# A two-layer cross-attention kernel: one step laid out anew on four engines

## The chip, the core and the metric

The kernel runs on one core of a Trainium2 chip. The core has five engines that run their own instruction streams and meet through semaphores: TensorE (PE, matmuls; PEld is its weight load), VectorE (DVE), ScalarE (ACT), GpSimd (POOL) and SyncE (SP, which here only issues transfers). TensorE writes into eight PSUM banks, from which VectorE and ScalarE carry results out. The metric is the device time of one execution in microseconds (us).

## What is computed

Eight tiles of 128 tokens by 128 features (`x`) and as many of context go through two layers, in full float32. The weights are 128x512 and the attention has 8 heads of 64.

```python
def _L0_xattn_ref(x, context, Wq1, Wk1, Wv1, Wq2, Wk2, Wv2, alpha_attn, Wout, bout):
    q1, k1, v1 = (_split_heads(x @ W) for W in (Wq1, Wk1, Wv1))
    q2, k2, v2 = (_split_heads(context @ W) for W in (Wq2, Wk2, Wv2))
    attn1 = softmax(q2 @ k1.T * SCALE); out1 = attn1 @ v1
    attn2 = softmax(q1 @ k2.T * SCALE); out2 = attn2 @ v2
    alpha = sigmoid(alpha_attn)
    return (out1 * alpha + out2 * (1 - alpha)) @ Wout + bout
...
x = x + _L0_xattn_ref(_layernorm(x), ctx_1024, ...)
x = x + _L0_ffn_ref(_layernorm(x), Wg, We, be)        # top-1 gate, capacity 128
x = x + _L1_xattn_ref(_layernorm(x), ctx_1024, Wq, Wk, Wv, Wo, bo)   # softmax(q k.T) v
x = x + _L1_ffn_ref(_layernorm(x), router_w, W1, b1, W2, b2)         # top-1 of 8 experts
```

(The block is a shortened paraphrase of the reference.)

## The kernel before, in words

A step k handles three tiles at once, each at another stage. Tile nA = k+1 is in the first layer's attention: its two score sets are called **d1** (q2 with k1) and **d2** (q1 with k2). Tile nB = k is in the first layer's gate (h_b, y, the choice of an expert, x2, h_2) and then in the scores **dl** of the second layer's attention (ql with kl). Tile nC = k-1 weighs its dl, is joined into x3, normalised (h_c) and stored. Steps 0 and 1 are written out, steps 2 to 6 are a loop, step 7 is written out, and then comes a tail with the second layer's experts.

The order on every engine is written by hand in a function `step(k, b, c, nxt)` per engine, where b and c say that a tile nB and nC is there and nxt that another tile follows. Each engine takes its instructions strictly in that order, so an instruction that waits for a semaphore holds up all behind it.

The way of one score set: TensorE's `scores` writes 16 matmuls into the banks s_even and s_odd. VectorE's `lowest` takes row minima. ScalarE's `exp_half` makes four exponentials for each half into `probs`. VectorE's `divide` multiplies a half by alpha over its sum. TensorE turns the half into t_even or t_odd (`turn_half`, `turn_probs`). ScalarE (`turned`; VectorE's `turned_odd` for the odd half of dl) copies it to `probs_t`. TensorE's `weigh` multiplies it with v1, v2 or vl into o_a or o_b, ScalarE copies that out, and `join_heads` multiplies it with the output weight into m0. The three score sets share the banks s_even and s_odd, t_even and t_odd, and the tiles `probs` and `probs_t`.

Projections go into two banks, m0 and m1: `project` (four matmuls into 128x512, transposed results: q1, k1, q2, k2, ql, kl) and `project_rows` (one matmul of 512 columns: v1, v2, vl). A bank must be carried out before its next user writes it. vl is copied to `vl_next` by ScalarE, and GpSimd's `move_vl` copies that to `vl` when the old `vl` has been weighed (`ob_mm`). `turn_next` turns the next tile's context and normalised x into t_odd, and VectorE copies both to `xc_t`. GpSimd's `rstd` takes the root for each normalisation.

What the prediction calls "the root" is `rstd`, "the gate" is `gate_choice` and `gate_result`, "statistics" is `stats`, "the normalisation" is `normed`.

## Time and profile before

| | us |
|---|---|
| median of 3 runs (lowest, highest) | 264.22 (263.73, 267.14) |
| the profiled execution's own time | 264.94 |
| its span, first to last instruction | 263.2 |
| TensorE busy (share of the span) | 226.4 (86%) |
| VectorE busy | 177.3 (67%) |
| ScalarE busy | 139.4 (53%) |
| GpSimd busy | 75.8 (29%) |

The mean granted clock of TensorE is 0.971 of full speed. "Busy" of TensorE is the time in which at least one matmul is in the pipe, and matmuls overlap: what a group of matmuls costs is read from the start of the group to the start of the next one. A row of the timeline gives the start, the duration of the merged piece, engine, line, operation, what is written from what (buffer numbers left out: q1 and q2 both read "q"), the shape, the count, and in brackets how long the engine was idle before and who released it. In the timeline a projection into 128x512 is a row x8 (each float32 matmul leaves two records) and half a turn a row x4.

### The profile page before, as it was taken

Reading aid. Unit: us, or ns where it says so; the run is one execution under the profiler, and the core shown is the slowest. Engines: PE = TensorE matmul, PEld = TensorE weight load, DVE = VectorE, ACT = ScalarE, POOL = GpSimd, SP = SyncE. Lnnn points to the kernel's source line nnn. Section 1 sums busy time; section 2 is a strip of 40 time slices with the busy share of each in tenths; the row PEclk is TensorE's granted clock in tenths of the full one; section 3 lists DMA queues with packets and bytes.
Section 4 is the critical chain, followed back from the end, with each engine's and each line's share of the span. In section 5 each row is a group of like instructions: output and inputs, shape, how many; then the busy total and the mean of one; then the engine's idle time right before and its main releaser. Section 6 shows DMA issues by size and latency. Waiting matters only on the chain.

```text
span 263.2 us, 5882 instructions
## 1 busy us (share of the span) xinstructions
PE 226.4 (86%) x1962; PEld 177.7 (68%) x1962; DVE 177.3 (67%) x524; ACT 139.4 (53%) x570; POOL 75.8 (29%) x171
## 2 busy tenths in 40 slices
PE   6797878999899999989999998999977985969970
PEld 2675765976687587668777875976754564948860
DVE  2265588788779878886987788688754888413320
ACT  1158066756557674666765466666673733015530
POOL 4010123023511502350252235023315220175453
PEclk9989999999999999999999999999999997799996
DMA  5960030011003000200300030000000000053000
GB/s 142 356 193 2 0 102 2 0 39 64 24 1 100 0 20 22 78 20 0 100 0 20 3 97 20 0 2 1 20 2 19 2 2 21 23 159 82 16 29 25
DMA packets 13952, 11.90 MB, mean 45 GB/s; under 512 B 1445, under 2 KB 11352, under 8 KB 13936
## 3 DMA queue, kind: packets, MB, share of 16 engines
q1 hardware_dynamic: 12816, 9.90, 12.6%
q0 software_dynamic: 752, 1.64, 2.2%
q10 hardware_dynamic: 368, 0.16, 0.3%
q8 instruction: 9, 0.15, 0.2%
q14 instruction: 7, 0.06, 0.1%
HBM read 9.66 MB, written 2.15 MB: 45 GB/s over the span
## 4 chain that ended last, share of the span: by engine, by line
issue 31%; PE 28%; DVE 16%; POOL 11%; ACT 8%; DMA 4%; POOLq 1%; DVEq 0%; ACTq 0%
PE m L931 7%; DVE low L643 3%; PE t_even L1312 3%; PE m L935 3%; ACT probs L479 3%; POOL rstd L347 3%; DMA alpha<-_L_xattn_alpha_attn_dram 2%; PE s_even L1155 2%; PE m L978 2%; PE s_even L943 2%; PE o_a L967 2%; DMA xg<-rows_dram,g_idx 1%; POOL rstd_n L347 1%; PE o_b L967 1%; POOL ht_all L403 1%
## 5 line engine op out<-in xcount | busy, mean ns | idle before, releaser
L485 ACT COPY probs_t<-t_even 128x512 f32<-128x512 f32 x24 | 14.1, 588 | 42.1 <-PE t_even L949 42.1
L479 ACT ACTIVATE probs<-s_even,low 128x128 f32<-128x128 f32 x96 | 34.3, 380 | 1.1 <-DVE low L643 1.1
L479 ACT ACTIVATE probs<-s_odd,low 128x128 f32<-128x128 f32 x96 | 34.4, 393 | 0.0
L931 PE MATMUL m<-xc_t,wk 128*128 128x128 f32 x192 | 26.9, 285 | 0.0
L650 DVE SCALAR_TENSOR_TENSOR probs<-probs,alpha,rsum 128x512 f32<-128x512 f32 x32 | 25.4, 795 | 1.1
L935 PE MATMUL m<-wv,xc_t 128*128 128x512 f32 x48 | 25.3, 611 | 0.3 <-ACT q L471 0.3
L931 PEld LDWEIGHTS m<-xc_t,wk 128*128 128x128 f32 x192 | 24.5, 200 | 0.2 <-issue 0.2
L479 ACT ACTIVATION_READ_ACCUMULATOR probs<-s_odd,low 128x1 f32 x96 | 22.4, 233 | 0.0
L345 POOL TENSOR_TENSOR rstd_b<-mv_b,eps_col 128x1 f32<-128x1 f32 x8 | 1.5, 190 | 69.4 <-DVE mv_b L627 69.4
L479 ACT ACTIVATION_READ_ACCUMULATOR probs<-s_even,low 128x1 f32 x96 | 20.9, 218 | 0.0
L943 PE MATMUL s_even<-k,q 64*128 64x128 f32 x128 | 18.5, 285 | 2.2 <-DVE k L635 1.6
L931 PE MATMUL m<-xc_t,wq 128*128 128x128 f32 x128 | 19.6, 301 | 0.2 <-DVE xc_t L635 0.2
L967 PEld LDWEIGHTS o_a<-probs_t,v 128*64 128x64 f32 x256 | 13.9, 136 | 8.2 <-issue 8.0
L643 DVE TENSOR_REDUCE low<-s_even 128x4 f32<-128x512 f32 x24 | 16.4, 683 | 4.3 <-PE s_odd L943 4.3
L931 PEld LDWEIGHTS m<-xc_t,wq 128*128 128x128 f32 x128 | 17.5, 211 | 2.3 <-issue 1.4
L943 PE MATMUL s_odd<-k,q 64*128 64x128 f32 x128 | 18.6, 286 | 0.0
L943 PEld LDWEIGHTS s_even<-k,q 64*128 64x128 f32 x128 | 15.4, 187 | 4.2 <-ACT q L471 1.7
L967 PE MATMUL o_a<-probs_t,v 128*64 128x128 f32 x256 | 17.5, 278 | 0.5
L949 PE MATMUL t_odd<-ident,probs 128*128 128x128 f32 x96 | 14.8, 277 | 3.5 <-DVE probs L650 3.4
L643 DVE TENSOR_REDUCE low<-s_odd 128x4 f32<-128x512 f32 x24 | 16.3, 679 | 0.0
L949 PE MATMUL t_even<-ident,probs 128*128 128x128 f32 x96 | 15.3, 282 | 0.3 <-DVE probs L650 0.2
L943 PEld LDWEIGHTS s_odd<-k,q 64*128 64x128 f32 x128 | 15.4, 187 | 0.0
(247 smaller groups left out, 538.8 us busy)
## 6 DMA issues: line engine op xcount, KB each, us to landing
w<-in_L_ffn_W_dram SPq DMA_DIRECT2D x16, 256.0 KB, 3.0
rows_dram<-rows_all SPq DMA_DIRECT2D x8, 128.0 KB, 1.7
wq<-in_L_xattn_Wq_dram SPq DMA_DIRECT2D x3, 256.0 KB, 5.0
wk<-in_L_xattn_Wk_dram SPq DMA_DIRECT2D x3, 256.0 KB, 6.3
wv<-in_L_xattn_Wv_dram SPq DMA_DIRECT2D x3, 256.0 KB, 6.5
x_in<-in_x_dram SPq DMA_DIRECT2D x8, 64.0 KB, 1.8
out_dram<-acc SPq DMA_DIRECT2D x2, 256.0 KB, 2.5
ctx_in<-in_ctx_dram SPq DMA_DIRECT2D x7, 64.0 KB, 1.9
```

The costliest lines, as they stand in the source:

```text
L347: nc.gpsimd.tensor_tensor(r[:, 1:2], r[:, 0:1], minus_half[:, :], ALU.pow).then_inc(r_s, 1)
L479: last = nc.scalar.activation(probs[:, par, c, :], chunks(s_bank[par])[:, c, :], ACT.Exp, bias=low[:, par, c:c + 1], scale=-1.0, accum_out ...
L485: nc.scalar.copy(probs_t[:, par, :, :], chunks(t_bank[par])).then_inc(tsb[par], 1)
L643: V.tensor_reduce(low[:, par, :], chunks(s_bank[par]), AX.X, ALU.min).then_inc(low_s, 1)
L650: V.scalar_tensor_tensor(out=probs[:, par, :, :], in0=probs[:, par, :, :], scalar=by, in1=rsum[:, par, :].unsqueeze(2).broadcast_to([P, C, ...
L931: last = mm(chunks(bank)[:, c, :], w[:, c * P:(c + 1) * P], src, start=True, stop=True)
L935: mm(bank[:, :], src, w[:, :], start=True, stop=True).then_inc(done, 1)
L943: last = mm(chunks(s_bank[par])[:, c, :], q[rows, c, :], kk[rows, c, :], start=True, stop=True)
L949: last = turn(chunks(t_bank[par])[:, c, :], probs[:, par, c, :], ident[:, :])
L967: last = mm(chunks(bank)[par * DH:(par + 1) * DH, c, :], v[:, 2 * c + par, :], probs_t[:, par, c, :], start=(fresh and c == 0), stop=(done ...
L978: last = mm(bank[:, 0:D], att_t[:, c, :], w[:, c, :], start=(c == 0), stop=(c == C - 1))
L1312: last = mm(t_even[:, 0:CAP1], w2[:, e, c, :], hid[:, e % 2, c, :], start=(c == 0), stop=(c == FC - 1))
```

## The change

Nothing is computed otherwise, and outside the steps only the first projections are written out and two loads of weights change places. Inside the step:

- The two projection banks get a fixed sequence of users: m0 takes v1, vl, x3's join, ql, q2, x1's join; m1 takes q1, k2, v2, kl, k1. Before, m0 took k2, x3's join, vl, q2, x1's join (in the loop) and m1 took q1, v1, v2, ql, kl, k1.
- The two halves of a turn are no longer one behind the other: the even half of dl comes ahead of the d1 scores, the odd half after k2; v2 and x3's join stand between the halves of d1.
- kl and ql, and the turns of the next tile, stand ahead of the weighing of v1 and of the dl scores. q2 stands ahead of the weighing of v2.
- ScalarE scales ql by -SCALE while it copies it out of PSUM; before, VectorE did.
- VectorE splits the two minima of d2 (`lowest_half`), takes both quotients of d2 ahead of h_c, and copies kl ahead of dl's minima, once the dl scores that read the old kl are done (`dl_mm`).
- GpSimd moves vl at the head of its step.

The order on the engines, as compiled, at three places of the loop. First TensorE at the head of the step, behind the turn of dl's even half and the d1 scores: m0 and m1 are the projection banks, o_b the bank of gate, h_b and weighed dl, t_even and t_odd the banks of turned halves. Before:

```order
L949 MATMUL t_even<-ident,probs 128x128 [waits dl_w]
L949 MATMUL t_even<-ident,probs 128x128 x3
L949 MATMUL t_odd<-ident,probs 128x128 [waits dl_w,d2_tsb_odd]
L949 MATMUL t_odd<-ident,probs 128x128 x3
L1015 MATMUL o_b<-ident,h_b 128x128 [waits b_h]
L931 MATMUL m1<-xc_t,wq1 128x128 x4
L1021 MATMUL o_b<-we_wg,h_bt 128x136 [waits bt_sb]
L931 MATMUL m0<-xc_t,wk2 128x128 [waits x1_s]
L931 MATMUL m0<-xc_t,wk2 128x128 x3
L967 MATMUL o_b<-probs_t,vl 64x128 [waits dl_tsb_even,dl_tsb_odd,vl_moved,y_s]
```

With the change, behind the d1 scores:

```order
L930 MATMUL m1<-xc_t,wq1 128x128 x4
L1015 MATMUL o_b<-ident,h_b 128x128 [waits b_h]
L934 MATMUL m0<-wv1,xc_t 128x512 [waits x1_s]
L1022 MATMUL o_b<-we_wg,h_bt 128x136 [waits bt_sb]
L930 MATMUL m1<-xc_t,wk2 128x128 [waits q1_sb]
L930 MATMUL m1<-xc_t,wk2 128x128 x3
L948 MATMUL t_odd<-ident,probs 128x128 [waits dl_w,d2_tsb_odd]
L948 MATMUL t_odd<-ident,probs 128x128 x3
L934 MATMUL m0<-wv,xc_t 128x512 [waits v1_sb]
L1120 MATMUL o_a<-pick,before 128x8 [waits g_pick]
L1122 MATMUL o_a<-pick_sum,ones 128x8 [waits pick_sum_s]
L966 MATMUL o_b<-probs_t,vl 64x128 [waits dl_tsb_even,dl_tsb_odd,vl_moved,y_s]
```

The q1 projection now stands ahead of the turn of h_b, v1 and vl have come forward, and the odd half of dl is turned behind k2.

Second, TensorE from the turn of h_2 to the dl scores (wq gives ql, wk gives kl, wv gives vl, wv2 gives v2). Before:

```order
L1051 MATMUL o_b<-ident,h_2 128x128 [waits b2_h]
L935 MATMUL m1<-wv2,xc_t 128x512 [waits v1_sb]
L967 MATMUL o_a<-probs_t,v1 64x128 [waits d1_tsb_odd,d1_tsb_even,g_kept]
L967 MATMUL o_a<-probs_t,v1 64x128 x7
L931 MATMUL m1<-h_2t,wq 128x128 [waits v2_sb,b2t_sb]
L931 MATMUL m1<-h_2t,wq 128x128 x3
L1066 MATMUL o_b<-ident,h_c 128x128 [waits c_h]
L935 MATMUL m0<-wv,xc_t 128x512 [waits x3_s]
L943 MATMUL s_even<-kl,ql 128x128 [waits d2_exp,kl_sb,ql_sb]
```

With the change:

```order
L1060 MATMUL o_b<-ident,h_2 128x128 [waits b2_h]
L930 MATMUL m1<-xc_t,wk 128x128 [waits v2_sb]
L930 MATMUL m1<-xc_t,wk 128x128 x3
L930 MATMUL m0<-h_2t,wq 128x128 [waits x3_s,b2t_sb]
L930 MATMUL m0<-h_2t,wq 128x128 x3
L981 ISA [waits d1_tsb_odd]
L982 MATMUL t_odd<-ident,ctx_in 128x128 [waits ctx_in_s]
L984 MATMUL t_odd<-ident,xn 128x128 [waits n_xn]
L966 MATMUL o_a<-probs_t,v1 64x128 [waits d1_tsb_odd,d1_tsb_even,g_kept]
L966 MATMUL o_a<-probs_t,v1 64x128 x7
L942 MATMUL s_even<-kl,ql 128x128 [waits d2_exp,kl_sb,ql_sb]
```

kl, which stood behind the dl scores, and ql are now projected ahead of the weighing of v1, and so are the turns of the next tile.

Third, ScalarE from h_b's copy to the copies in the middle of the step (probs from s_even and s_odd are the exponentials of d1). Before:

```order
L467 COPY h_bt<-o_b 128x128 [waits bt_mm]
L479 ACTIVATE probs,wsum<-s_even,low 128x128 [waits dl_tmm,d1_low]
L479 ACTIVATE probs,wsum<-s_even,low 128x128 x3
L471 ACTIVATE q1<-m1 128x512 [waits q1_mm]
L496 ACTIVATE lg,gate<-lg 128x8 [waits g_less]
L479 ACTIVATE probs,wsum<-s_odd,low 128x128 [waits dl_tmm,d1_low]
L479 ACTIVATE probs,wsum<-s_odd,low 128x128 x3
L467 COPY att_bt<-o_b 128x512 [waits ob_mm]
L467 COPY v1<-m1 128x512 [waits v1_mm]
```

With the change:

```order
L466 COPY h_bt<-o_b 128x128 [waits bt_mm]
L470 ACTIVATE q1<-m1 128x512 [waits q1_mm]
L466 COPY v1<-m0 128x512 [waits v1_mm]
L478 ACTIVATE probs,wsum<-s_even,low 128x128 [waits dl_tmm,d1_low]
L478 ACTIVATE probs,wsum<-s_even,low 128x128 x3
L478 ACTIVATE probs,wsum<-s_odd,low 128x128 [waits dl_tmm,d1_low]
L478 ACTIVATE probs,wsum<-s_odd,low 128x128 x3
L495 ACTIVATE lg,gate<-lg 128x8 [waits g_less]
L466 COPY vl_next<-m0 128x512 [waits vl_mm,vl_moved]
L466 COPY att_bt<-o_b 128x512 [waits ob_mm]
```

The copies of q1 and v1 now stand ahead of d1's exponentials, and vl_next's copy, with its wait for GpSimd's move, ahead of att_bt.

The diff, cut to what the rows above don't show (TensorE's step is left to them):

```diff
@@ -273,8 +273,8 @@
             sp.dma_start(x_in[:, :], x[0]).then_inc(x_in_s, 16)
             sp.dma_start(wq2[:, :], L0_xattn_Wq2).then_inc(wq2_in, 16)
             sp.dma_start(wk1[:, :], L0_xattn_Wk1).then_inc(wk1_in, 16)
+            sp.dma_start(wq1[:, :], L0_xattn_Wq1).then_inc(wq1_in, 16)
             sp.dma_start(wv1[:, :], L0_xattn_Wv1).then_inc(wv1_in, 16)
-            sp.dma_start(wq1[:, :], L0_xattn_Wq1).then_inc(wq1_in, 16)
             sp.dma_start(wk2[:, :], L0_xattn_Wk2).then_inc(wk2_in, 16)
             sp.dma_start(wv[:, :], L1_xattn_Wv).then_inc(wv_in, 16)
             sp.dma_start(wv2[:, :], L0_xattn_Wv2).then_inc(wv2_in, 16)
@@ -380,11 +380,13 @@
 
             def step(k, b, c, nxt):
                 nA, nB, nC = k + 1, k, k - 1
+                if b:
+                    count_choice(nB)
+                    move_vl(nB, c)
+                if b:
+                    rstd(mv_2, rstd_2, b2_mv, b2_rstd, nB)
                 if nxt:
                     rstd(mv_n, rstd_n, n_mv, n_rstd, k + 2)
-                if b:
-                    count_choice(nB)
-                    rstd(mv_2, rstd_2, b2_mv, b2_rstd, nB)
                 if c:
                     rstd(mv_c, rstd_c, c_mv, c_rstd, nC)
                 if b:
@@ -393,9 +395,6 @@
                     pool.wait_ge(x3_s, nC)
                     nc.gpsimd.tensor_copy(rows_all[:, bass.ds(k - 2, 1), D:2 * D].rearrange("p a d -> p (a d)"),
                                           x3[:, :]).then_inc(x3_all_s, 1)
-                if b:
-                    move_vl(nB, c)
-                if c:
                     pool.wait_ge(c_h, nC)
                     nc.gpsimd.tensor_copy(rows_all[:, bass.ds(k - 2, 1), 0:D].rearrange("p a d -> p (a d)"),
                                           h_c[:, :]).then_inc(h_all_s, 1)
@@ -501,26 +500,24 @@
                     turned(0, dl_tmm, dl_tsb, nC)
                 if b:
                     out_of_psum(h_bt[:, :], o_b[:, 0:P], bt_mm, bt_sb, nB)
-                if not b:
-                    queries(q1[:, :, :], chunks(m1), q1_mm, q1_sb, nA)
+                queries(q1[:, :, :], chunks(m1), q1_mm, q1_sb, nA)
+                out_of_psum(v1[:, :, :], by_head(m0), v1_mm, v1_sb, nA)
                 exp_half(0, d1_low, *before_d1(k, c, d2_tmm, dl_tmm), d1_exp, nA)
-                if b:
-                    queries(q1[:, :, :], chunks(m1), q1_mm, q1_sb, nA)
+                exp_half(1, d1_low, *before_d1(k, c, d2_tmm, dl_tmm), d1_exp, nA)
                 if b:
                     gate_exp(nB)
-                exp_half(1, d1_low, *before_d1(k, c, d2_tmm, dl_tmm), d1_exp, nA)
+                    act.wait_ge(vl_moved, nB)
+                out_of_psum(vl_next[:, :, :], by_head(m0), vl_mm, vl_sb, nA)
                 if c:
                     out_of_psum(att_bt[:, :, :], chunks(o_b), ob_mm, ob_sb, nC)
-                out_of_psum(v1[:, :, :], by_head(m1), v1_mm, v1_sb, nA)
+                exp_half(0, d2_low, d1_tmm, nA, d2_exp, nA)
                 turned(0, d1_tmm, d1_tsb, nA)
                 if b:
                     out_of_psum(h_2t[:, :], o_b[:, 3 * P:4 * P], b2t_mm, b2t_sb, nB)
                 turned(1, d1_tmm, d1_tsb, nA)
-                exp_half(0, d2_low, d1_tmm, nA, d2_exp, nA)
                 exp_half(1, d2_low, d1_tmm, nA, d2_exp, nA)
                 if b:
-                    act.wait_ge(vl_moved, nB)
-                out_of_psum(vl_next[:, :, :], by_head(m0), vl_mm, vl_sb, nA)
+                    queries(ql[:, :, :], chunks(m0), ql_mm, ql_sb, nB)
                 if c:
                     out_of_psum(h_ct[:, :], o_b[:, 0:P], ct_mm, ct_sb, nC)
                 turned(0, d2_tmm, d2_tsb, nA)
@@ -634,13 +631,17 @@
                 dve.wait_ge(mm, n)
                 V.tensor_copy(dst, src).then_inc(done, 1)
 
+            def lowest_half(par, mm, low_s, exp_before, n_before, n):
+
+                dve.wait_ge(mm, n)
+                if not (isinstance(n_before, int) and n_before == 0):
+                    dve.wait_ge(exp_before, half(n_before, par))
+                V.tensor_reduce(low[:, par, :], chunks(s_bank[par]), AX.X, ALU.min).then_inc(low_s, 1)
+
             def lowest(mm, low_s, exp_before, n_before, n):
 
-                dve.wait_ge(mm, n)
                 for par in range(2):
-                    if not (isinstance(n_before, int) and n_before == 0):
-                        dve.wait_ge(exp_before, half(n_before, par))
-                    V.tensor_reduce(low[:, par, :], chunks(s_bank[par]), AX.X, ALU.min).then_inc(low_s, 1)
+                    lowest_half(par, mm, low_s, exp_before, n_before, n)
 
             def divide(par, exp_s, rec, done, n, by):
 
@@ -714,50 +715,48 @@
                 if b:
                     normed(h_b[:, :], x1[:, :], mv_b, rstd_b, b_rstd, b_h, nB)
                 lowest(d1_mm, d1_low, *before_d1(k, c, d2_exp, dl_exp), nA)
+                if b:
+                    gate_choice(nB, o_b[:, P:P + D + E])
                 if c:
                     turned_odd(dl_tmm, dl_tsb, nC)
-                if b:
-                    gate_choice(nB, o_b[:, P:P + D + E])
-                if not b:
-                    copy(k2[:, :, :], chunks(m0), k2_mm, k2_sb, nA)
+                copy(k2[:, :, :], chunks(m1), k2_mm, k2_sb, nA)
                 divide(0, d1_exp, d1_rec, d1_w, nA, alpha[:, 2:3])
-                if b:
-                    copy(k2[:, :, :], chunks(m0), k2_mm, k2_sb, nA)
                 if nxt:
                     dve.wait_ge(x_in_s, 16 * (k + 2))
                     stats(x_in[:, :], stat_n, mv_n, n_mv, k + 2)
                 if b:
                     gate_result(nB, o_a[:, 0:E])
+                lowest_half(0, d2_mm, d2_low, d1_exp, nA, nA)
                 divide(1, d1_exp, d1_rec, d1_w, nA, alpha[:, 2:3])
                 if b:
                     normed(h_2[:, :], x2[:, :], mv_2, rstd_2, b2_rstd, b2_h, nB)
-                lowest(d2_mm, d2_low, d1_exp, nA, nA)
+                copy(v2[:, :, :], by_head(m1), v2_mm, v2_sb, nA)
+                lowest_half(1, d2_mm, d2_low, d1_exp, nA, nA)
                 if c:
                     dve.wait_ge(x3_mm, nC)
                     dve.wait_ge(xb2_s, nC)
                     V.tensor_tensor(x3[:, :], m0[:, 0:D], xb2[:, :], ALU.add).then_inc(x3_s, 1)
                     dve.wait_ge(x3_s, nC)
                     stats(x3[:, :], stat_c, mv_c, c_mv, nC)
-                copy(v2[:, :, :], by_head(m1), v2_mm, v2_sb, nA)
-                if c:
-                    normed(h_c[:, :], x3[:, :], mv_c, rstd_c, c_rstd, c_h, nC)
                 if nxt:
                     normed(xn[:, :], x_in[:, :], mv_n, rstd_n, n_rstd, n_xn, k + 2)
                 divide(0, d2_exp, d2_rec, d2_w, nA, alpha[:, 3:4])
-                if b:
-                    dve.wait_ge(ql_mm, nB)
-                    V.tensor_scalar(ql[:, :, :], chunks(m1), -SCALE, None, ALU.mult).then_inc(ql_sb, 1)
                 divide(1, d2_exp, d2_rec, d2_w, nA, alpha[:, 3:4])
-                if b:
-                    lowest(dl_mm, dl_low, d2_exp, nA, nB)
+                if c:
+                    normed(h_c[:, :], x3[:, :], mv_c, rstd_c, c_rstd, c_h, nC)
                 if nxt:
                     copy(xc_t[:, :, :], chunks(t_odd)[:, 0:2, :], n_mm, n_sb, k + 2)
+                if b:
+                    dve.wait_ge(dl_mm, nB)
                 copy(kl[:, :, :], chunks(m1), kl_mm, kl_sb, nA)
                 if b:
-                    divide(0, dl_exp, dl_rec, dl_w, nB, 1.0)
+                    lowest(dl_mm, dl_low, d2_exp, nA, nB)
                 if nxt:
                     dve.wait_ge(q2_mm, k + 2)
                     V.tensor_scalar(q2[:, :, :], chunks(m0), -SCALE, None, ALU.mult).then_inc(q2_sb, 1)
+                if b:
+                    divide(0, dl_exp, dl_rec, dl_w, nB, 1.0)
+                if nxt:
                     copy(k1[:, :, :], chunks(m1), k1_mm, k1_sb, k + 2)
                 if c:
                     dve.wait_ge(x3_all_s, nC)
@@ (TensorE)
...
-                pe.wait_ge(n_sb, nA)
-                if second:
-                    both_copied(d2_tsb, 1)
-                turn_probs(d1_w, dl_tsb if c else None, nC, d1_tmm, nA)
+                if c:
+                    pe.wait_ge(dl_tsb[0], nC)
+                elif b:
+                    pe.wait_ge(d2_tsb[0], nB)
+                turn_half(0, d1_w, d1_tmm, nA)
+                loaded(k, 0, wv2_in)
+                project_rows(m1, wv2, c_t, v2_mm)
...
```

## Rows read from the trace of the kernel before

**Rows 1.** Timeline of TensorE, loop step k = 5; idle before in brackets.

```profile
125.76 0.63 PE L949 MATMUL t_odd<-ident,probs 128*128 128x128 f32 x4 [0.27 <-DVE probs L650]
126.58 0.33 PE L1015 MATMUL o_b<-ident,h_b 128*128 128x128 f32 x1 [0.20 <-DVE h_b L631]
...
129.94 1.12 PE L935 MATMUL m<-wv,xc_t 128*128 128x512 f32 x2
130.90 0.17 PE L1114 MATMUL o_a<-pick,before 128*128 128x8 bf16 x1
...
133.11 0.60 PE L949 MATMUL t_even<-ident,probs 128*128 128x128 f32 x4
133.64 0.63 PE L949 MATMUL t_odd<-ident,probs 128*128 128x128 f32 x4
134.33 0.33 PE L1051 MATMUL o_b<-ident,h 128*128 128x128 f32 x1
...
135.60 1.09 PE L967 MATMUL o_a<-probs_t,v 128*64 128x128 f32 x16
137.00 1.13 PE L931 MATMUL m<-h_2t,wq 128*128 128x128 f32 x8 [0.31 <-DVE v L635]
...
138.08 1.02 PE L935 MATMUL m<-wv,xc_t 128*128 128x512 f32 x2
139.74 0.37 PE L943 MATMUL s_even<-kl,ql 64*128 64x128 f32 x1 [0.64 <-DVE ql L749]
...
143.19 1.09 PE L967 MATMUL o_a<-probs_t,v 128*64 128x128 f32 x16
144.22 1.16 PE L931 MATMUL m<-xc_t,wq 128*128 128x128 f32 x8
...
146.25 1.13 PE L978 MATMUL m<-wout,att_at 128*128 128x128 f32 x8
...
148.40 0.66 PE L949 MATMUL t_even<-ident,probs 128*128 128x128 f32 x4
149.33 0.63 PE L949 MATMUL t_odd<-ident,probs 128*128 128x128 f32 x4 [0.27 <-DVE probs L650]
```

**Rows 2.** Timeline of VectorE in the same step.

```profile
129.30 0.17 DVE L648 RECIPROCAL rsum<-wsum 128x4 f32<-128x4 f32 x1
129.51 0.75 DVE L650 SCALAR_TENSOR_TENSOR probs<-probs,alpha,rsum 128x512 f32<-128x512 f32 x1
130.18 0.68 DVE L635 COPY k<-m 128x512 f32<-128x512 f32 x1
...
132.56 0.15 DVE L648 RECIPROCAL rsum<-wsum 128x4 f32<-128x4 f32 x1
...
138.06 1.02 DVE L650 SCALAR_TENSOR_TENSOR probs<-probs,alpha,rsum 128x512 f32<-128x512 f32 x1
```

**Rows 3.** Timeline of GpSimd in the same step.

```profile
137.94 0.60 POOL L379 COPY vl<-vl_next 128x512 f32<-128x512 f32 x1
```

**Rows 4.** Chain that ended last: start, us, what; steps 0 and 7.

```profile
14.71 0.60 ACT q L471
15.31 2.80 ACT probs L479 x16
18.16 0.37 PE s_even L943
...
24.97 0.64 PE t_odd L949 x4
...
29.71 1.13 PE m L978 x8
...
191.31 1.14 PE m L978 x8
```

**Rows 5.** TensorE by stretch: length, busy, granted clock, DMA share, GB/s; step 0.

```profile
8.00:12.00 4.00, 2.41 (x23) 1.00 1.12 353
12.00:16.00 4.00, 4.00 (x27) 0.57 1.13 322
```

114 lines of the change are left out of this document (59 added, 55 removed).

## The prediction

> **What bounds the kernel now.** I read the timeline of TensorE first, over one pass of the loop, because it is by far the busiest engine in the table above. The odd half of the dl transposes starts at 125.76 and again at 149.33: one step takes 23.57 us [rows 1]. Inside it the groups of matmuls follow each other without a gap as long as their operands are there. The reader should get the unstalled prices out of the starts: a weighing 1.03 (143.19 to the projection at 144.22), two projections 2.03, a join and a scores group together 2.15 (146.25 to 148.40), a row projection (v1, v2, vl) 0.96 (129.94 to 130.90), a half of transposes 0.53 (133.11 to 133.64) [rows 1]. Five places are longer than their price: dl even half to odd half 0.93, so 0.40 lost; odd half to the h_b turn 0.82, 0.29 lost; d1 odd half to the h_2 turn 0.69, 0.16 lost; weighing v1 to the ql projection 1.40, 0.37 lost; vl to the dl scores 1.66, 0.70 lost [rows 1]. That is 1.92 us. The rest, 21.65, is TensorE's own work, at full clock here. So TensorE's order is what the step waits for, and 1.92 is the most that an order without any stall could save per step, if no new stall came. Each of the five waits is on VectorE: the quotient of the odd half, h_b, h_2, the v2 copy and ql are the releasers or stand just ahead of them.
>
> **The change, part by part.** No arithmetic is added or removed on any engine in the loop; instructions move, and the scaling of ql (one 128x512 pass) goes from VectorE to ScalarE. So the sum is made of stalls that go and stalls that come. I walked the new order in units of the rows, counting from the start of the dl scores of one step: join into x1 at 5.4, dl even half 6.4, d1 scores 6.9, q1 8.0, then h_b, v1, k2, dl odd half at 11.6, vl 12.1, weighing 13.2, d2 scores 14.3, d1 even half 15.3, v2 15.8, join into x3 16.8, d1 odd half 17.8, kl 18.6, ql 19.7, the turns of the next tile 20.7, weighing v1 21, dl scores again at 22.
>
> The dl odd half stands 5.2 us behind the even one instead of 0.53, so its quotient is long there: 0.40 goes. The ql projection is now 2.3 ahead of the dl scores (itself, the two turns, one weighing 1.03); its way out is 1.13 to the last result and 0.60 for the scaling, as q1's [rows 1, 4], some 1.75, on an engine that has ended its odd d2 exponentials by then: 0.70 goes, with half a microsecond to spare. The v2 copy no longer stands ahead of ql but ahead of kl.
>
> *Stall that stays: h_b.* From the join into x1 (146.25, one step earlier 122.68) to the h_b turn (126.58) lie 3.90 us of sum, statistics, GpSimd's root and normalisation [rows 1]. Nothing of that chain is changed. The new TensorE work in between is join and scores 2.15, half 0.53, projection 1.02, together 3.70: 0.20 stays of the old 0.69.
>
> *Stall that comes: kl behind the v2 copy.* On VectorE the new order runs from the dl odd half: 0.70 until its copy starts (0.63 long, with a hop), copy 0.60, k2 copy 0.60 (0.68 long, the next starts 0.08 before its end, as 129.51 plus 0.75 stands against 130.18), divide 0.88 (129.30 to 130.18), statistics and gate 1.78 (130.18 to 132.56 less the copy), even d2 minimum 0.60, odd divide 0.88, h_2 about 0.4 (estimate, under a copy's), v2 copy 0.60, release 0.06: 7.1 [rows 2]. TensorE meanwhile has half 0.53, vl 0.96, count and scores and join 2.21 (130.90 to 133.11), weighing 1.03, half 0.53, v2 0.96, half 0.53, h_2 turn 0.2: 6.95 [rows 1]. So 0.15 comes.
>
> *Contention.* A divide ran 0.75 at 129.51 and 1.02 at 138.06, just when GpSimd moved vl (137.94, 0.60 long) [rows 2, 3]. In the new order the move sits beside the gate's small operations, but the two d2 divides lie beside GpSimd's xb2 and row copies: 0.27 each, behind which h_c must come before its turn, with some 0.2 to spare. Bounds 0 and 0.54; I take 0.3. The Trainium skill (GPSIMD Engine Reference, Specifications) says that GpSimd shares its SBUF interfaces with VectorE and contends with instructions that read two SBUF inputs; the divide does, and the two rows agree.
>
> Step in the loop: 21.65 + 0.20 + 0.15 + 0.3 = 22.3, a gain of 1.27. Step 1 has stalls of the same kinds; I give it the same (estimate), so six steps, 7.6. Step 7 has no next tile: from join to join 191.31 against 146.25 + 23.57, 21.49 long, of which I take half of the ql and dl stalls, 0.5 [rows 1, 4].
>
> *Step 0 loses.* There ScalarE scaled q1 at 14.71 and began the d1 exponentials at 15.31, 2.80 long, and the d2 scores started on their end at 18.16 [rows 4]. Now the copy of v1 stands ahead of them. The v1 projection follows q1 at about 14.5 and runs mostly at the half clock, 1.2 GHz (granted 0.57 from 12 to 16 us [rows 5]): done near 16.2, copied by 16.85, exponentials until 19.65, scores at 19.75, 1.6 late. Of this 1.0 comes back: from the d2 odd half (24.97) to the join (29.71) were 4.74 [rows 4], as the next tile's turns stood behind the copy of that half; now half, q2, weighing and k1 make 3.6. Net +0.6. The swap of the wq1 and wv1 loads costs between nothing and the 1.5 us until the initial loads thin out at 16 [rows 5]; wv1 is the fifth of them and I take nothing.
>
> Moved at no cost, and their cover: GpSimd's move of vl now stands ahead of the root for h_2, ends some 15.1 into the step, and that root's input comes at 16.2; if it came later, h_2, then kl would. ScalarE's vl_next and att_bt copies behind that move end by 16.2, the join needs them at 16.8. The kl copy ahead of the dl minimum puts the minimum 0.6 later; TensorE has q2, a weighing, k1 and the join to do before it needs those exponentials, 0.5 to spare. SP's loads of the next tile are released about 2 us earlier and nobody waits for them. The tail is unchanged code and only starts earlier.
>
> Sum: -7.6 - 0.5 + 0.6 = -7.5 on the profiled 264.94, 257.4. That run lies 0.7 above the median shown, 264.22, so I forecast 256.7.
>
> **Rivals.** *VectorE takes over.* The kl stall rests on 7.1 against 6.95, two lists almost equal. If both divides in that list and the normalisation meet GpSimd as the divide at 138.06 did (0.27 each), the step is 22.3 + 0.8 = 23.1: gain 0.47 a step, -2.8 - 0.3 + 0.6, 261.7. For it: VectorE would work without a gap from the dl odd half to the next dl scores. Against: the long GpSimd operations fall elsewhere in the walk.
>
> *TensorE's clock falls in step 0.* The new hole before the d2 scores is about 1.7 us (vl done near 18.05, scores at 19.75). The engine was granted 0.57, which is 1.2 GHz for most of it, from 12 to 16, after a stretch in which it was busy 2.41 of 4 us [rows 5]. A second fall there would put scores, half and projection at double price, about 1.5 us more: 258.2. The Trainium skill (TensorE: Matmul & The Clock Gate, What's actually happening) says the slow clock is the default and idleness brings it back; by it, as by the row, this would cost what is given here. Whether this hole is enough I can't read.
>
> *ScalarE hangs on the move of vl; slower.* vl_next is now copied in mid-step, and behind that wait stand att_bt and the even d2 exponentials. The move itself waits for the weighing of the same step. It has 0.55 to spare; every microsecond beyond delays the join into x3 and all after it. From 1.8 late the gain is gone; at 3 us late it is +1.2 a step, about 271. The row gives the move 0.60 [rows 3], so it must be queued behind something that I have overlooked.
>
> *No new stall at all.* 21.65 a step: -11.5 - 0.5 + 0.6, 252.8.
>
> **How the numbers follow.** Forecast 0.58, own range 254.5 to 259.5 (contention at its two bounds moves it by 1.8, step 0 by 1); VectorE 0.18; clock 0.12; move of vl 0.08; no stall 0.04. The range 253.5 to 262 takes the forecast, the clock case and about half of VectorE's. Two per cent, about what a measurement of this kernel can tell from no change, is 258.9. Faster: 0.55 of the forecast, 0.07 of the clock case, 0.02 and 0.04, together 0.68; same 0.24; slower 0.08.
>
> **What would show it.** Start to start of the dl odd half 22.3 in the loop; no stall ahead of the dl scores; the h_b turn waiting about 0.2 on VectorE; kl waiting a little on the v2 copy; d2 scores of step 0 near 19.7 and step 1's d1 scores about 0.6 later than before. Wrong if TensorE waits at kl for over half a microsecond, if ScalarE stands at vl_next until after 16 us into the step, or if the granted clock of 20 to 24 us is under 1.

## The result, and the profile after

The kernel got faster than forecast. In one series of runs the changed kernel took 252.25 us (median of 4 runs, 251.31 to 253.64) beside 264.01 us for the kernel before; the ratio is 0.951, with a 95% interval of 0.945 to 0.956. Forecast were 256.7 us and a range of 253.5 to 262. The profiled execution took 252.21 us with a span of 250.4 (before 263.2). TensorE is busy 220.7 us of it, VectorE 171.0, ScalarE 143.1, GpSimd 75.8, and the mean granted clock is 0.975.

The first view is again TensorE's timeline over one step of the loop, with the columns of [rows 1].

```profile
135.30 1.06 PE L977 MATMUL m<-wout,att_at 128*128 128x128 f32 x8
...
137.81 1.16 PE L930 MATMUL m<-xc_t,wq 128*128 128x128 f32 x8
139.13 0.33 PE L1015 MATMUL o_b<-ident,h_b 128*128 128x128 f32 x1 [0.15 <-DVE h_b L628]
...
141.30 0.60 PE L948 MATMUL t_odd<-ident,probs 128*128 128x128 f32 x4
...
142.78 1.09 PE L966 MATMUL o_b<-probs_t,vl 128*64 128x128 f32 x16
...
146.25 1.05 PE L977 MATMUL m<-wo,att_bt 128*128 128x128 f32 x8
147.48 0.63 PE L948 MATMUL t_odd<-ident,probs 128*128 128x128 f32 x4 [0.18 <-DVE probs L651]
147.95 0.27 PE L1060 MATMUL o_b<-ident,h 128*128 128x128 f32 x1
148.25 1.16 PE L930 MATMUL m<-xc_t,wk 128*128 128x128 f32 x8
149.24 1.06 PE L930 MATMUL m<-h_2t,wq 128*128 128x128 f32 x8
150.13 0.27 PE L982 MATMUL t_odd<-ident,ctx_in 128*128 128x128 f32 x1
...
150.44 1.09 PE L966 MATMUL o_a<-probs_t,v 128*64 128x128 f32 x16
...
152.56 0.33 PE L1086 MATMUL o_b<-ident,h_c 128*128 128x128 f32 x1
152.73 0.60 PE L948 MATMUL t_even<-ident,probs 128*128 128x128 f32 x4
153.16 0.60 PE L948 MATMUL t_odd<-ident,probs 128*128 128x128 f32 x4
...
155.84 1.16 PE L930 MATMUL m<-xc_t,wk 128*128 128x128 f32 x8
156.83 1.06 PE L977 MATMUL m<-wout,att_at 128*128 128x128 f32 x8
```

The same groups come 21.53 us later in the next step (joins into x1 at 135.30 and 156.83, for instance), against 23.57 before. A half of transposes takes 0.43 here (152.73 to 153.16), not the 0.53 of [rows 1]. The odd half of dl (141.30) waits for nothing, and between the weighing of v1 (150.44) and the turn of h_c behind the dl scores (152.56) lie 2.12, a weighing and a scores group without a gap. Two waits are marked: h_b, 1.32 behind the start of q1, and d1's odd half, 1.23 behind the start of the join into x3.

The table has the whole, cut at the d1 scores of step 0 and then at the join into x1 that ends each step (step 7's at 191.31 before [rows 4], at 177.73 now). The join is the mark that both orders share: from step 2 on, the change puts the even half of dl ahead of the d1 scores. The third column is a second profile of the same changed kernel, taken later on another chip (run a_again below).

| part | forecast | first profile | second profile |
|---|---|---|---|
| start to the d1 scores of step 0 (11.38 before) | 0 | +0.17 | +0.40 |
| from there to the join of step 0 (18.31 before) | +0.6 | -0.96 | +0.62 |
| step 1 (22.15 before) | -1.27 | -1.82 | -1.81 |
| steps 2 to 6 (117.98 before) | -6.35 | -10.38 | -10.38 |
| step 7 (21.49 before) | -0.5 | -0.59 | -0.60 |
| tail (71.89 before) | 0 | +0.78 | -0.03 |
| sum | -7.5 | -12.8 | -11.8 |

Most of the surprise is in the loop: 4.0 of 5.3 us in the first profile and of 4.3 in the second. Step 1 adds 0.55 in both. Step 0 is the other large part of the first, and the second profile takes it back. VectorE's timeline of the changed kernel, from h_b to the d2 divides, shows the places on which the forecast put new costs:

```profile
138.60 0.47 DVE L628 TENSOR_SCALAR h_b<-x,mv_b,rstd_b 128x128 f32<-128x128 f32 x1 [0.44 <-POOL rstd_b L347]
...
140.58 0.17 DVE L682 TENSOR_REDUCE gate<-o_b 128x1 f32<-128x8 f32 x1 [0.32 <-PE o_b L1022]
...
141.94 0.69 DVE L674 COPY probs_t<-t_odd 128x512 f32<-128x512 f32 x1 [0.20 <-PE t_odd L948]
...
146.58 0.75 DVE L651 SCALAR_TENSOR_TENSOR probs<-probs,alpha,rsum 128x512 f32<-128x512 f32 x1
...
149.94 0.75 DVE L651 SCALAR_TENSOR_TENSOR probs<-probs,alpha,rsum 128x512 f32<-128x512 f32 x1
...
150.82 0.75 DVE L651 SCALAR_TENSOR_TENSOR probs<-probs,alpha,rsum 128x512 f32<-128x512 f32 x1
```

GpSimd's timeline of the same kernel, beside the two d2 divides:

```profile
150.46 0.55 POOL L371 TENSOR_TENSOR xb<-x,bo_b 128x128 f32<-128x128 f32 x1
150.96 0.76 POOL L396 COPY rows_all<-x 128x128 f32 x1
```

The two d2 divides take 0.75 each beside GpSimd's work; it is GpSimd's row copy that is stretched. And from h_b (138.60) to the end of the quotient for d1's odd half (146.58 + 0.75 = 147.33), 8.73 us, VectorE has only the two small gaps marked; TensorE's half follows 0.15 later, at 147.48.

### The profile page after: what moved, and what is told of

It reads as the page before. It is cut to its first block, busy times and chain, and to the rows that moved or that the text cites. A ratio compares the mean times of both kernels' runs of the same rounds, so it can differ in the third digit from the quotient of the medians.

```text
span 250.4 us, 5901 instructions
## 1 busy us (share of the span) xinstructions
PE 220.7 (88%) x1962; PEld 179.2 (72%) x1962; DVE 171.0 (68%) x517; ACT 143.1 (57%) x577; POOL 75.8 (30%) x171
## 4 chain that ended last, share of the span: by engine, by line
PE 44%; issue 18%; DVE 17%; ACT 8%; POOL 6%; DMA 5%; POOLq 0%; DVEq 0%
PE m L930 10%; PE s_even L942 5%; ACT probs L478 4%; PE o_a L966 4%; PE t_odd L948 4%; PE m L934 3%; PE t_even L1318 3%; POOL rstd_b L347 3%; DMA alpha<-_L_xattn_alpha_attn_dram 2%; DVE probs L651 2%; PE m L977 2%; PE s_even L1161 2%; DVE low L639 2%; DVE k L632 2%; DMA xg<-rows_dram,g_idx 1%
## 5 line engine op out<-in xcount | busy, mean ns | idle before, releaser
L930 PE MATMUL m<-xc_t,wk 128*128 128x128 f32 x192 | 27.6, 288 | 0.2
L930 PEld LDWEIGHTS m<-xc_t,wk 128*128 128x128 f32 x192 | 23.8, 195 | 4.0 <-issue 2.2
L651 DVE SCALAR_TENSOR_TENSOR probs<-probs,alpha,rsum 128x512 f32<-128x512 f32 x32 | 24.3, 761 | 1.1
L934 PE MATMUL m<-wv,xc_t 128*128 128x512 f32 x48 | 24.6, 594 | 0.0
L478 ACT ACTIVATION_READ_ACCUMULATOR probs<-s_odd,low 128x1 f32 x96 | 23.2, 241 | 0.0
L930 PEld LDWEIGHTS m<-xc_t,wq 128*128 128x128 f32 x128 | 16.3, 200 | 2.4 <-DVE xc_t L632 1.4
```

Source lines behind the costliest of these rows:

```text
L478: last = nc.scalar.activation(probs[:, par, c, :], chunks(s_bank[par])[:, c, :], ACT.Exp, bias=low[:, par, c:c + 1], scale=-1.0, accum_out ...
L651: V.scalar_tensor_tensor(out=probs[:, par, :, :], in0=probs[:, par, :, :], scalar=by, in1=rsum[:, par, :].unsqueeze(2).broadcast_to([P, C, ...
L930: last = mm(chunks(bank)[:, c, :], w[:, c * P:(c + 1) * P], src, start=True, stop=True)
L934: mm(bank[:, :], src, w[:, :], start=True, stop=True).then_inc(done, 1)
```

## The experiments

The theory after these rows: a step is a round through three stretches, the chain from the join into x1 to h_b (3.3 us: 135.30 to 138.60), VectorE's run from h_b to d1's odd quotient (8.73), and TensorE's list from there to the next join (9.35 from 147.48 to 156.83), with the hop of 0.15: together 21.53. The rival is that TensorE's list alone sets the step. Periods below are spacings of the same group in successive loop steps. Each ratio is to the kernel before in the same series of runs, where its median was 264.2 to 266.4 us.

### Is it TensorE's work?

```diff
-                project_rows(m0, wv, c_t, vl_mm)
+                mm(m0[:, 0:DH], c_t, wv[:, 0:DH], start=True, stop=True).then_inc(vl_mm, 1)
```

> The changed kernel, with vl projected over 64 of its 512 columns (the rest of vl keeps old numbers). The projection's 0.86 us of TensorE per step becomes about 0.11. Theory (a loop through the engines sets the step: join into x1, statistics, root, h_b, VectorE's run of work up to the odd d1 quotient, then TensorE from the d1 odd half to the next join): vl stands beside VectorE's run and not in the loop, so the loop step stays 21.5 within 0.15 and the time 252 within 1 us. Rival (TensorE's own work sets the step): 0.75 less per step over eight steps, about 246.

253.49 us, ratio 0.956 (0.947 to 0.965); the period is 21.54, unchanged. TensorE's timeline, from the short vl projection to the weighing:

```profile
142.59 0.33 PE L1031 MATMUL m<-wv,xc_t 128*128 128x64 f32 x2
...
143.63 0.62 PE L966 MATMUL o_b<-probs_t,vl 128*64 128x128 f32 x7 [0.68 <-DVE probs_t L674]
```

The projection shrank from 0.86 to 0.17 (this kernel leaves out the other columns of vl), and the weighing of vl then waited 0.68 for VectorE's copy of the odd half of dl. So the time freed on TensorE turned into waiting to the last tenth. It also shows what the vl projection does in the new order: it is the cover for that copy.

### Parts of the change alone, in the kernel before

The first hands the scaling of ql to ScalarE, behind the odd d2 exponentials, and changes nothing else.

```diff
                 exp_half(1, d2_low, d1_tmm, nA, d2_exp, nA)
                 if b:
+                    queries(ql[:, :, :], chunks(m1), ql_mm, ql_sb, nB)
...
-                    dve.wait_ge(ql_mm, nB)
-                    V.tensor_scalar(ql[:, :, :], chunks(m1), -SCALE, None, ALU.mult).then_inc(ql_sb, 1)
```

> The kernel before, with one part of the change alone: ScalarE scales ql, behind the odd d2 exponentials and ahead of the vl_next copy; VectorE no longer does. Theory (in the kernel before TensorE sets the step, and each stall taken away is worth its length): the 0.70 ahead of the dl scores falls to about 0.1, 0.55 to 0.6 a step over seven steps, about -4 us, 260. Rival (the gain is given back at the next wait, the odd half of dl or h_b, which hang on the same chain): the step keeps 23.57, time 264 within 1 us.

261.98 us, ratio 0.987 (0.981 to 0.993). The period is 22.85, 0.72 less. TensorE's timeline of this kernel, from vl to the dl scores:

```profile
159.81 1.02 PE L933 MATMUL m<-wv,xc_t 128*128 128x512 f32 x2
160.76 0.37 PE L941 MATMUL s_even<-kl,ql 64*128 64x128 f32 x1
```

From vl to the dl scores are now 0.95, not the 1.66 of [rows 1], and the wait of the ql projection for v2's copy stays at 0.31, as in [rows 1]. The 0.70 priced in the prediction for that wait is right, and nothing takes it back. In the changed kernel the opposite edit, ql back on VectorE between the two d2 divides:

```diff
-                    queries(ql[:, :, :], chunks(m0), ql_mm, ql_sb, nB)
...
+                    dve.wait_ge(ql_mm, nB)
+                    V.tensor_scalar(ql[:, :, :], chunks(m0), -SCALE, None, ALU.mult).then_inc(ql_sb, 1)
```

> The changed kernel, with the scaling of ql back on VectorE, between the two quotients of d2. Theory (the order of the projections freed the dl scores, not the engine): VectorE waits 0.52 for the dl scores just behind that place and takes the 0.60 up in it; the dl scores start without a stall; time 252 within 1 us. Rival (ScalarE's copy is what freed them): the dl scores wait some 0.5 a step, +3 to +4 us.

253.66 us, ratio 0.958 (0.951 to 0.965), period 21.535: nothing. There ql is projected 2.2 us ahead of the dl scores, and VectorE's copy, begun at 152.01 in that trace, was done when the weighing ahead of the scores ended at 152.87. Either the other engine or the earlier projection would have removed the wait; doing both pays once.

The second part alone: q1 ahead of the turn of h_b, and the odd half of dl behind k2 (with VectorE's copy of it moved behind the gate to match).

```diff
-                    turn_probs(dl_w, d2_tsb, nB, dl_tmm, nC)
+                    turn_half(0, dl_w, dl_tmm, nC)
+                loaded(k, 0, wq1_in)
+                project(m1, wq1, xn_t, q1_mm)
                 if b:
                     pe.wait_ge(b_h, nB)
                     turn(o_b[:, 0:P], h_b[:, :], ident[:, :]).then_inc(bt_mm, 1)
...
+                    pe.wait_ge(d2_tsb[1], nB)
+                    turn_half(1, dl_w, dl_tmm, nC)
                     pe.wait_ge(y_s, nB)
```

> The kernel before, with another part alone: the odd half of dl is turned behind k2 instead of beside the even half, and the q1 projection stands ahead of the h_b turn (VectorE copies the odd half behind the gate choice). Theory (TensorE sets the step): from the join into x1 to the h_b turn 3.90 stay, TensorE's work in between grows from 3.21 to about 3.55, so 0.35 of the two stalls of 0.69 remains and 0.35 a step goes, about -2.3 us, 262. Rival (a loop through h_b and VectorE's run already sets the step of the kernel before): h_b and all behind it come at the same time, time 264 within 0.7.

270.64 us, ratio 1.017 (1.012 to 1.023): slower. The period is 24.50, 0.93 more. TensorE's timeline of this kernel, y and the weighing of vl:

```profile
154.80 0.50 PE L1022 MATMUL o_b<-we_wg,h_bt 128*128 128x136 f32 x2 [0.36 <-ACT h_bt L467]
...
157.50 0.77 PE L967 MATMUL o_b<-probs_t,vl 128*64 128x128 f32 x10 [0.88 <-DVE probs_t L673]
```

The half itself no longer waits, but the weighing behind it waits 0.88 for its copy, and y waits 0.36 for ScalarE's copy of h_bt, since q1 no longer lies in between. Both the theory's 262 and the rival's 264 missed: the expectation had priced only the stalls that go. On VectorE the stretch from h_b to h_2, 7.87 in the kernel before, is 8.82 here, with short waits for y and for the half and one of 0.38 for TensorE's count; its 0.95 is the step's 0.93. In the whole change v1 stands where it covers the copy of h_bt, and vl where it covers the copy of the half (the second is shown by a_small_vl). That this part gains only together with those two moves is argued from the rows; no run has the three alone.

### Has a group one price?

In the kernel before, the weighing of vl is put behind the v1 projection and the count, right ahead of the d2 scores.

```diff
-                if c:
-                    pe.wait_ge(y_s, nB)
-                    pe.wait_ge(vl_moved, nC)
-                    weigh(o_b, vl, dl_tsb, nC, True, ob_mm)
                 loaded(k, 0, wv1_in)
...
                     count_choices(nB)
+                if c:
+                    pe.wait_ge(y_s, nB)
+                    pe.wait_ge(vl_moved, nC)
+                    weigh(o_b, vl, dl_tsb, nC, True, ob_mm)
```

> The kernel before, with nothing changed but the weighing of vl, which stands behind the v1 projection and the count, right ahead of the d2 scores, in place of ahead of the v1 projection. Theory (the price of a group on TensorE depends on its neighbours: going from a weighing or a scores group, which use 64 rows or 64 columns, to a full group and back costs about 0.1 each time): one such pair of changes goes, the step is 23.57 - 0.2 = 23.4, the whole about 1.2 us faster. Rival (a group has one price, as the prediction had it): 23.57, no change. Third: the join into x3 then waits for ScalarE's copy of the weighing, since only the scores, 1.09, lie between; what is gained at the pair comes back at the join.

265.51 us beside 266.43, ratio 0.995 (0.992 to 0.998). The period is 23.56 beside 23.57: no gain in the loop, against the expectation. TensorE's timeline of this kernel, from k2 to the turn of h_2, tells why, and something else:

```profile
128.95 1.05 PE L931 MATMUL m<-xc_t,wk 128*128 128x128 f32 x8
130.28 1.12 PE L935 MATMUL m<-wv,xc_t 128*128 128x512 f32 x2 [0.28 <-ACT q L471]
...
134.48 0.60 PE L949 MATMUL t_even<-ident,probs 128*128 128x128 f32 x4
134.92 0.60 PE L949 MATMUL t_odd<-ident,probs 128*128 128x128 f32 x4
135.41 0.33 PE L1051 MATMUL o_b<-ident,h 128*128 128x128 f32 x1
```

Without the weighing in between, v1 waits 0.28 for the bank that ScalarE must empty of q1. As that made TensorE later, the halves of d1 came at 0.44 and 0.49, where [rows 1] have 0.53 and 0.69. So the 0.53 that I had taken for the price of a half held a wait of 0.1 that no bracket marks. Of the 0.9 us between the medians none is in the loop; step 7 is 0.32 shorter (21.17 from join to join for 21.49), and the rest I can't place.

What held TensorE in this part of the step is seen on VectorE. Its timeline in the kernel before, h_b and h_2:

```profile
126.06 0.47 DVE L631 TENSOR_SCALAR h_b<-x,mv_b,rstd_b 128x128 f32<-128x128 f32 x1 [0.44 <-POOL rstd_b L347]
...
133.93 0.34 DVE L631 TENSOR_SCALAR h<-x,mv,rstd 128x128 f32<-128x128 f32 x1 [0.44 <-POOL rstd L347]
```

From h_b to h_2 are 7.87, without a gap on VectorE but the 0.44 for GpSimd's root. In b_pair, with another order on TensorE, they are 7.88 (127.13 to 135.01), and the period is the same. So in the kernel before, too, this third of the step was not TensorE's. The other direction of the pair, in the changed kernel: the turns of the next tile between the weighing of v1 and the dl scores.

```diff
-                if nxt:
-                    pe.wait_ge(d1_tsb[1], nA)
-                    turn_next(k + 2)
...
                 weigh(o_a, v1, d1_tsb, nA, True, None)
+                if nxt:
+                    pe.wait_ge(d1_tsb[1], nA)
+                    turn_next(k + 2)
```

> The changed kernel, with the two turns of the next tile moved from ahead of the weighing of v1 to between it and the dl scores, so that the two groups of narrow matmuls no longer stand side by side. Theory (a weighing or scores group costs 0.1 to 0.17 more when it follows full-size matmuls than when it follows another narrow group): from the ql projection to the dl scores 2.4 instead of 2.23, and as that stretch lies in the loop, +0.15 a step, about +1 us. Rival (side by side saves nothing): 2.23, time unchanged.

252.98 us, ratio 0.957 (0.950 to 0.965), period 21.68, 0.15 more. TensorE's timeline of this kernel, from ql to the dl scores:

```profile
149.78 1.06 PE L930 MATMUL m<-h_2t,wq 128*128 128x128 f32 x8
150.77 1.09 PE L966 MATMUL o_a<-probs_t,v 128*64 128x128 f32 x16
151.79 0.33 PE L982 MATMUL t_odd<-ident,ctx_in 128*128 128x128 f32 x1
...
152.16 0.37 PE L942 MATMUL s_even<-kl,ql 64*128 64x128 f32 x1
```

ql now takes 0.99 to the weighing where it took 0.89 to the turns, and the two turns take 0.37 where they took 0.31. To split a weighing from a scores group costs 0.15. The Trainium skill (TensorEngine Tiling (Array Packing), Key Properties) says that TensorE drains when its tiling mode changes; these rows agree for the way from full 128x128 matmuls to the narrow ones. They agree for the way back as well, which shows in the group behind: from the first of the two turns to the second are 0.17 behind the weighing, 0.11 behind ql; and k1, right behind a weighing, takes 0.99 (155.84 to 156.83 in the changed kernel), where ql, between full groups, takes 0.89 (149.24 to 150.13). From a weighing (128 rows, 64 columns) straight to a scores group (64 rows) they show no cost: the weighing takes 1.02 and the scores 1.09, as elsewhere.

### Is it VectorE's run?

The statistics of the next tile (0.61 us) put behind the v2 copy, so that d1's odd quotient comes earlier:

```diff
-                if nxt:
-                    dve.wait_ge(x_in_s, 16 * (k + 2))
-                    stats(x_in[:, :], stat_n, mv_n, n_mv, k + 2)
...
                 copy(v2[:, :, :], by_head(m1), v2_mm, v2_sb, nA)
+                if nxt:
+                    dve.wait_ge(x_in_s, 16 * (k + 2))
+                    stats(x_in[:, :], stat_n, mv_n, n_mv, k + 2)
```

> The changed kernel, with VectorE's statistics of the next tile (0.48 us) taken out from between the quotient of d1's even half and the gate result, and put behind the v2 copy. Nothing is left out. Theory (loop through the engines): 0.48 of VectorE's run leaves the loop, so a step of 21.05 to 21.2, some 2.0 to 3.0 us in all, about 249.5. Rival (TensorE's own work): no change, 252 within 0.7.

255.23 us, ratio 0.961 (0.954 to 0.968), period 21.76: 0.23 more, a miss. TensorE's timeline of this kernel, from the join into x3 to ql:

```profile
150.55 1.05 PE L977 MATMUL m<-wo,att_bt 128*128 128x128 f32 x8
151.60 0.63 PE L948 MATMUL t_odd<-ident,probs 128*128 128x128 f32 x4
...
152.37 1.16 PE L930 MATMUL m<-xc_t,wk 128*128 128x128 f32 x8
153.71 1.13 PE L930 MATMUL m<-h_2t,wq 128*128 128x128 f32 x8 [0.18 <-DVE x L738]
```

The wait at d1's odd half did shrink (join to half 1.05, was 1.23). But ql is the next user of bank m0 behind the join into x3, and VectorE reads that join (line 738) behind the statistics now: kl to ql takes 1.34, was 0.99. The fixed sequence of bank users made a wait out of work that nobody had waited for.

So the run was shortened at its other end. The odd half of dl goes right behind the turn of h_b, ahead of y (ScalarE's copy of v1 between the halves of d1's exponentials):

```diff
                     turn(o_b[:, 0:P], h_b[:, :], ident[:, :]).then_inc(bt_mm, 1)
+                if c:
+                    pe.wait_ge(d2_tsb[1], nB)
+                    turn_half(1, dl_w, dl_tmm, nC)
```

> The changed kernel, with the odd half of dl turned right behind the h_b turn, then y, then v1 and k2; ScalarE copies v1 between the two halves of the d1 exponentials. Nothing is left out. Theory (loop through the engines): VectorE's two waits in its run, 0.32 for y and 0.28 for the odd half, go, 0.3 to 0.5 a step, some 2 to 3 us, about 249.5. Rival (TensorE's own work sets the step): no change, 252 within 0.7. A second rival: the exponentials of d1's odd half come later than now, and the d2 scores with them, up to +2 us.

251.08 us, ratio 0.945 (0.941 to 0.949), period 21.35. VectorE's two gaps are gone, and d1's odd half waits no longer (join to half 0.89). VectorE's run is 0.27 shorter (8.46) and the step only 0.18: with that wait gone, TensorE's list from the turn of h_b on, which still waits for h_b, is the longer way. Then the v1 projection ahead of the turn of h_b as well, where it fills the wait for h_b, and VectorE's copy of the odd half ahead of the gate:

```diff
+                if b:
+                    pe.wait_ge(x1_s, nB)
+                project_rows(m0, wv1, xn_t, v1_mm)
                 if b:
                     pe.wait_ge(b_h, nB)
                     turn(o_b[:, 0:P], h_b[:, :], ident[:, :]).then_inc(bt_mm, 1)
```

> The changed kernel with the odd half of dl right behind the h_b turn (as in the run before, 21.35 a step), and now the v1 projection ahead of the h_b turn, and VectorE copies that odd half ahead of the gate. The h_b turn then waits for nothing. Theory (a step goes round through VectorE's run from h_b to the quotient of d1's odd half and the v2 copy, which is nearly as long as TensorE's list): of the 0.43 us stall at h_b only about 0.2 is gained, the rest comes up at kl or at d1's odd half: 21.15 a step, about 250. Rival (TensorE's list alone): the whole 0.43 goes: 20.9, about 248.5.

253.60 us, ratio 0.954 (0.948 to 0.960), period 21.84: slower, since I had left ScalarE's copy of v1 behind half of the exponentials. TensorE's timeline of this kernel, vl:

```profile
143.95 1.12 PE L934 MATMUL m<-wv,xc_t 128*128 128x512 f32 x2 [0.71 <-ACT v L466]
```

vl needs the bank of v1 and waits 0.71 for its copy. With ScalarE's order mended:

```diff
+                queries(q1[:, :, :], chunks(m1), q1_mm, q1_sb, nA)
                 if b:
                     out_of_psum(h_bt[:, :], o_b[:, 0:P], bt_mm, bt_sb, nB)
-                queries(q1[:, :, :], chunks(m1), q1_mm, q1_sb, nA)
+                    out_of_psum(v1[:, :, :], by_head(m0), v1_mm, v1_sb, nA)
                 exp_half(0, d1_low, *before_d1(k, c, d2_tmm, dl_tmm), d1_exp, nA)
```

> As the run with the v1 projection ahead of the h_b turn, but ScalarE now copies q1, h_bt and v1 in that order ahead of the exponentials; there the copy of v1 stood behind half of them and the vl projection waited 0.9 us for it. Theory (the changed kernel's own TensorE work, at the smallest spacing each group has in any of the traces, is 20.0 a step, and 1.5 are waits, of which 0.43 at h_b): the wait at h_b goes and no other of its size comes before d1's odd half; VectorE's run from h_b to the v2 copy then holds kl and d1's odd half: 21.1, about 249.7. Rival (21.3 is TensorE's work): no change against 21.35, 251.1.

249.58 us (248.94 to 250.75), ratio 0.941 (0.933 to 0.948): the lowest time of all. The period is 21.09. VectorE's timeline of this kernel, the two ends of the run:

```profile
137.97 0.47 DVE L630 TENSOR_SCALAR h_b<-x,mv_b,rstd_b 128x128 f32<-128x128 f32 x1 [0.44 <-POOL rstd_b L347]
...
145.51 0.75 DVE L653 SCALAR_TENSOR_TENSOR probs<-probs,alpha,rsum 128x512 f32<-128x512 f32 x1
```

From h_b to the end of the odd quotient it is 137.97 to 146.26, 8.29 us; in the changed kernel it was 8.73. The run is 0.44 shorter and so is the step, to the hundredth; the other stretches are what they were (3.30 to h_b, the hop of 0.15, 9.35 from the half to the join). That is the theory's best evidence.

The last two tried to take the statistics out of the run as well. In the one the turns of the next tile stand between the weighing of v1 and the dl scores (and ScalarE's copy of v1 still late), and on VectorE:

```diff
                     stats(x3[:, :], stat_c, mv_c, c_mv, nC)
-                if nxt:
-                    normed(xn[:, :], x_in[:, :], mv_n, rstd_n, n_rstd, n_xn, k + 2)
+                if nxt:
+                    dve.wait_ge(x_in_s, 16 * (k + 2))
+                    stats(x_in[:, :], stat_n, mv_n, n_mv, k + 2)
                 divide(0, d2_exp, d2_rec, d2_w, nA, alpha[:, 3:4])
                 divide(1, d2_exp, d2_rec, d2_w, nA, alpha[:, 3:4])
+                if nxt:
+                    normed(xn[:, :], x_in[:, :], mv_n, rstd_n, n_rstd, n_xn, k + 2)
```

> The same, with the statistics of the next tile (0.61 us on VectorE) taken out of that run and put behind the statistics of x3, the normalisation of the tile behind the two d2 divides, and the turns of the next tile between the weighing of v1 and the dl scores. Theory: VectorE's run is 0.6 shorter, so the rest of the h_b stall goes too, less 0.15 for the turns that split the weighing from the scores: 20.7 to 20.9 a step, about 247.5. Rival: the root of the next tile, now behind that of x3 on GpSimd (0.2 and 0.55 to 0.88), comes late, TensorE waits at the turns, and the step is 21.3 or more.

261.66 us, ratio 0.981 (0.975 to 0.988), period 22.79: vl still waits 0.71 for v1's copy, and now the turn of the normalised tile waits 0.58 for VectorE, as the rival had it. In the other, VectorE has the same order up to there, the turns stand behind the dl scores, kl's copy behind dl's minima, and v1's copy is early:

```diff
                     scores(ql, kl, dl_mm)
+                if nxt:
+                    pe.wait_ge(d1_tsb[1], nA)
+                    turn_next(k + 2)
...
-                if b:
-                    dve.wait_ge(dl_mm, nB)
-                copy(kl[:, :, :], chunks(m1), kl_mm, kl_sb, nA)
                 if b:
                     lowest(dl_mm, dl_low, d2_exp, nA, nB)
+                copy(kl[:, :, :], chunks(m1), kl_mm, kl_sb, nA)
```

> The same, and the statistics of the next tile (0.61 us on VectorE) taken out of that run and put behind those of x3; the turns of the next tile stand behind the dl scores, so that they come late enough for the root, and the kl copy behind the dl minima. Theory: VectorE's run is 0.6 shorter, the waits at kl and d1's odd half go, 20.5 to 20.8 a step, about 247. Rival: the turns, the copy of the turned tile and the odd d2 half now follow each other in one bank, and what is gained there is lost at that half: 21.1 or more.

251.60 us, ratio 0.949 (0.941 to 0.956), period 21.28: 0.19 more than without, again a miss. VectorE's timeline of this kernel, in the stretch that was to become shorter:

```profile
143.64 0.75 DVE L655 SCALAR_TENSOR_TENSOR probs<-probs,alpha,rsum 128x512 f32<-128x512 f32 x1
144.50 0.16 DVE L701 RECIPROCAL gate<-gate 128x1 f32<-128x1 f32 x1
...
144.79 0.41 DVE L709 TENSOR_TENSOR gate<-gate 128x1 f32<-128x1 f32 x1
145.24 0.35 DVE L712 SCALAR_TENSOR_TENSOR x<-ybe,gate,x 128x128 f32<-128x128 f32 x1
```

From the first quotient to x2 it took 1.60, with the statistics in the middle 1.59. The gate's reciprocal waits for ScalarE's exponential of the gate, which ends at 144.48 there, and the small product behind it took 0.41, not 0.17, beside GpSimd's move of vl, which began 0.21 earlier (144.58). The statistics had filled a hole. The 0.19 that came on top is TensorE's: the two halves of d2 take 0.57 and 0.49 behind the turns of the next tile, where they took 0.44 each, the place that the rival had named.

### Step 0 and the clock

The changed kernel once more, without an edit:

> The changed kernel once more, beside three others on one chip: about 252.3 us, step 21.53. It asks about step 0. Theory: whether TensorE's granted clock falls between 12 and 16 us is an accident of the execution (it fell in the kernel before, in the one with ql back on VectorE and in the one with late statistics, and not in five others), so it may fall or not in this profile with the same order of instructions as before. Rival: the new order keeps the clock up, then the stretch is granted 1.00 again; one more 1.00 does not prove that, a fall refutes it.

253.65 us (252.08 to 254.46), ratio 0.951 (0.945 to 0.957). The stretches of step 0 (length, then TensorE, its weight loads, VectorE, ScalarE, GpSimd busy, granted clock, DMA share, GB/s) in the first profile of the changed kernel:

```profile
8.00:12.00 4.00, 2.72 (x23) 2.54 (x23) 1.31 (x7) 0.69 (x2) 0.00 (x0) 1.00 1.11 350
12.00:16.00 4.00, 4.00 (x34) 2.90 (x30) 1.54 (x3) 1.90 (x7) 0.00 (x0) 1.00 1.14 322
```

And in this one:

```profile
8.00:12.00 4.00, 1.73 (x14) 1.55 (x15) 1.31 (x7) 0.69 (x2) 0.00 (x0) 0.97 0.89 304
12.00:16.00 4.00, 4.00 (x26) 3.41 (x26) 1.29 (x2) 0.36 (x1) 0.00 (x0) 0.60 0.94 285
```

One program, and once the clock stayed at 2.4 GHz from 12 to 16, once it was 1.2 GHz for most of it. The d2 scores of step 0 started at 18.22 and at 20.03, and from the d1 scores of step 0 to those of step 1 it took 18.35 and 19.93. All of the difference lies where the clock was down: d1 scores to q1 2.01 in place of 1.09, q1 to v1 1.65 in place of 0.99. So the fall costs 1.6 us, and whether it comes between 12 and 16 is not settled by the order of this kernel. TensorE had been busy 2.72 of the 4 us ahead in the one and 1.73 in the other, with less arriving by DMA, and had stood idle 1.28 and 2.27 right ahead of the d1 scores. In the kernel before it stood idle 1.59 there and the clock fell [rows 5]; it fell in b_split too (0.66 from 12 to 16), which the expectation leaves out. The Trainium skill (TensorE: Matmul & The Clock Gate, What's actually happening) says that activity releases the throttle, and that one kernel can differ from run to run in this; these two profiles agree.

The kernel before, with eight matmuls on constants ahead of the d1 scores of step 0:

```diff
+                if not b:
+                    keep_awake(s_even, 8)
                 scores(q2, k1, d1_mm)
```

> The kernel before, with eight matmuls on constants put ahead of the first d1 scores, in the hole of 9.7 to 11.4 us in which TensorE waits. Nothing is left out. Theory (the clock's fall to 0.57 in 12 to 16 cost step 0 about 1 us, and the hole brought it): granted clock 1.00 in 12 to 16, the d1 exponentials start near 14.1 instead of 15.2, time 1 us less, 263. Rival (the fall comes or not whatever stands in the hole, or is hidden): the time stays 264 within 0.5.

265.73 us, ratio 1.000 (0.997 to 1.004). The clock was 1.00 from 12 to 16, but 0.63 from 8 to 12: it was at 1.2 GHz from 8 to 10 already, ahead of the added matmuls, of which the first started at 9.86. Partly at that clock, they pushed the d1 scores from 11.38 to 12.19. From there to the join it took 17.36 in place of 18.31, so what the clock gave back was lost ahead of it. Nothing was won.

## Why the prediction came out as it did

**What holds the step.** The step that failed is this: "The rest, 21.65, is TensorE's own work, at full clock here. So TensorE's order is what the step waits for, and 1.92 is the most that an order without any stall could save per step". The change saved 2.04, with three waits left in it. Two things in that step were wrong.

First, TensorE's order did not hold the whole step, before the change either (b_pair). The kernel before goes round through 3.38 from the join to h_b, 8.27 from h_b to the turn of h_2 (126.06 to 134.33), mostly VectorE's, and 11.92 of TensorE's list to the next join (146.25): together 23.57. In the changed kernel these are 3.30, 9.35 (138.60 to 147.95) and 8.88, together 21.53. TensorE's stretch lost 3.04: v2 and vl, 1.10 and 0.96, now stand beside VectorE's stretch, and the ql and dl waits, 0.37 and 0.70, went; that makes 3.13, and the other groups changed by little. VectorE's stretch grew by 1.08. The prediction's sum counted a moved group as nothing, whichever engine sets the pace where it goes. This account is read from the rows; no run moved v2 and vl alone.

Second, the prices. I took spacings of one trace for prices, and each small excess for work. The smallest spacing that each group has in any of the loops read here is less; the kernel before itself had a projection at 0.89 (q1, 126.75 to y at 127.64) and a half at 0.43 (141.33 to 141.76):

| group (per step) | price in the prediction | smallest spacing |
|---|---|---|
| projection into 128x512 (6) | 1.02 | 0.89 |
| join (2) | 1.06 | 0.89 |
| row projection (3) | 0.96 | 0.86 |
| half of transposes (6) | 0.53 | 0.43 |
| weighing (3), scores (3) | 1.03, 1.09 | 1.02, 1.09 |

With about 1.1 for the small matmuls that is 19.7, so of the 23.57 before 3.9 were waits and ways into and out of narrow groups, and of the 21.53 after 1.8. That the half's 0.53 held waiting is shown (b_pair); that splitting a weighing from a scores group costs 0.15 is shown (a_turn_between). A projection takes 0.99 right behind a weighing and 0.99 to 1.07 right ahead of one, 0.89 between full groups. Weighings and scores stand in six runs a step before and in four now, as two scores groups follow a weighing directly; at 0.2 to 0.3 a run for both ways, 0.4 to 0.6 a step is this and no wait (an estimate from those spacings). That the remaining tenths are waits I infer from the spacings alone; no bracket marks them.

**The five stalls.** The dl odd half and the ql and dl waits went as forecast, 0.40, 0.37 and 0.70, each at its place. *h_b*: 0.20 was to stay; the spacing from q1 is 1.32 against 0.89, so 0.43 stayed (0.10 of it is the way out of the scores: in d_v1_act, where nothing waits there, q1 takes 0.99), because the work put ahead of it was cheaper than priced: join, half, scores and q1 3.40 (0.89, 0.53, 1.09, 0.89) in place of 3.70. *kl*: 0.15 was forecast; from the turn of h_2 to kl 0.30 against 0.11, so 0.19. Not foreseen: 0.34 at d1's odd half. By the prediction's own lists its quotient ends 6.04 behind the start of dl's odd half and TensorE comes to it at 6.22, with 0.18 to spare. VectorE's 6.04 was right (141.30 to 147.33, 6.03); TensorE would have come at 5.84.

**Contention.** This term failed by its whole size, 0.3 a step; its lower bound, 0, came. The divides stayed at 0.75, and GpSimd's copy took 0.76 in place of 0.29. In the loop, then: the three waits make 0.96, where 0.65 was forecast with contention counted in, and what remains of 21.53 is 20.57, 1.08 under the floor of 21.65. So 22.3 became 21.53; five times 0.8 is the 4.0 of the table.

**Steps 0, 1, 7 and the tail.** Step 1 gained 1.82 for 1.27, nearly as much as a loop step. Step 7 was right, 0.59 for 0.5. Step 0 was forecast at +0.6 under the clock of the kernel before; with such a clock it is +0.62 from its d1 scores on, d2 scores at 20.03 for 19.75. In the first profile the clock stayed up, which is worth 1.6 and is not the change's doing. The tail's +0.78 is likewise not repeated (-0.03).

**The rivals.** *No new stall*, 252.8, had the time and not the reason: there are new stalls, in front of less work. *VectorE takes over* had a mechanism that is there (its run is in the round, as d_v1_act shows), at 21.5 and not 23.1, as nothing stretched it. *The clock* fell in some executions, but not behind the hole ahead of the d2 scores: that was 1.66 long in the changed kernel, and from 16 to 24 the clock was 1.00. *The move of vl* took 0.60 at 144.10; ScalarE waited 0.81 for it and then 0.69 for VectorE's minimum all the same.

## What to carry to other kernels

Before a moved group is counted as nothing, ask which engine sets the pace where it stood and where it goes. A floor made of spacings of one trace holds the small waits of that trace: take for each group the smallest spacing found anywhere with the same neighbours, and give what exceeds it as a range, to both sides. Moving a group uncovers what it had covered: list for each moved group the copies that ran beneath it (b_split, a_small_vl), and for each bank its next user (a_stats_late, c_v1_first). When two edits remove one wait, count it once, and when three engines take turns in a round, only what shortens the round pays: 0.44 of VectorE's run was 0.44 of the step, and 0.69 of TensorE's work was nothing.

## What the runs showed of the hardware

VectorE and GpSimd slow each other, and in the pairs below the later one to start paid. In the kernel before, GpSimd's move began at 137.94 and the divide at 138.06: the divide took 1.02, the move 0.60 [rows 2, 3]. In step 7 of it the divide came first; VectorE's timeline of the kernel before, step 7:

```profile
184.80 0.75 DVE L650 SCALAR_TENSOR_TENSOR probs<-probs,alpha,rsum 128x512 f32<-128x512 f32 x1
```

GpSimd's, at the same place:

```profile
184.92 1.10 POOL L379 COPY vl<-vl_next 128x512 f32<-128x512 f32 x1
```

There the move took 1.10. After the change the divide (150.82) came ahead of the row copy (150.96), and the copy paid; in d_v1_stats the move (144.58) came ahead of the small product (144.79), and the product paid. The Trainium skill (GPSIMD Engine Reference, Specifications) says that the two contend when VectorE reads two SBUF inputs; the four pairs agree. That the later one pays is no rule: the divide at 150.82 also began inside GpSimd's xb (150.46, 0.55 long) and still took 0.75.

One more pair stands in the round itself, in both kernels, and the prediction's term looked only at the new ones. GpSimd's timeline of the changed kernel, the root for h_b:

```profile
137.70 0.87 POOL L347 TENSOR_TENSOR rstd_b<-rstd_b,minus_half 128x1 f32<-128x1 f32 x1
```

VectorE's divide of dl's odd half begins at 137.44, 0.26 ahead of it. In step 1, where no tile weighs its dl yet, the same root took 0.55 (at 31.24). So 0.32 of the chain from the join to h_b lies beside that divide; no run here takes it away.
